# A Mamba block and a mixture of experts: gates in another bank, a neighbour batch's front moved, constant matmuls added, and a split last store

**Profile.** How to read it: one execution, slowest core, us unless ns; L and a number is a source line. 1 busy time by engine, 2 the same in 40 slices (tenths; PEclk the granted TensorE clock), 3 DMA queues, 4 the chain that set the end, 5 groups by cost and what they waited for, 6 DMA issues and landing times.

```text
span 389.2 us, 6828 instructions
## 1 busy us (share of the span) xinstructions
PE 360.5 (93%) x2275; PEld 321.3 (83%) x2275; DVE 260.1 (67%) x449; ACT 216.8 (56%) x539; POOL 196.2 (50%) x152
## 2 busy tenths in 40 slices
PE   4646688899999999999999999999999999999996
PEld 2333466688999988999999889989999999999995
DVE  3379987579998547799877566799864534354443
ACT  2667765657764426477543445485523346565662
POOL 0479996078995002389852002799730024445442
PEclk9659899899999999999999999999999999999999
DMA  7397870169622324886322125974231244233320
GB/s 232 114 319 253 252 229 7 47 177 315 202 83 81 83 57 111 247 308 183 113 81 81 54 92 149 325 220 145 90 83 56 67 131 144 82 85 91 100 56 27
DMA packets 30735, 54.20 MB, mean 139 GB/s; under 512 B 3282, under 2 KB 8564, under 8 KB 30708
## 3 DMA queue, kind: packets, MB, share of 16 engines
q1 hardware_dynamic: 30708, 53.86, 45.5%
HBM read 52.54 MB, written 1.31 MB: 138 GB/s over the span
## 4 chain that ended last, share of the span: by engine, by line
PE 82%; DVE 9%; DMA 3%; issue 3%; ACT 1%; POOL 1%; DVEq 0%; POOLq 0%; SPq 0%; ACTq 0%
PE acc L527 39%; PE z L546 12%; PE z L548 11%; PE z L547 11%; DVE dA L753 5%; DMA bt<-bc 2%; PE z L448 2%; PE dA L467 1%; DMA bc<-xd 1%; PE acc L436 1%; PE acc L532 1%; PE misc L484 1%; PE misc L458 1%; PE misc L479 1%; DVE ya L766 1%
## 5 line engine op out<-in xcount | busy, mean ns | idle before, releaser
L527 PE MATMUL acc<-hg,w 128*128 128x256 f32 x564 | 133.6, 379 | 0.3 <-DVE hg L853 0.3
L678 ACT ACTIVATE z<-z,par 128x256 f32<-128x256 f32 x188 | 76.0, 440 | 99.3 <-PE z L548 99.2
L905 POOL TENSOR_TENSOR bu<-bt,du 128x512 f32<-128x512 f32 x64 | 81.1, 1279 | 86.0 <-DMA bt<-bc 58.8
L546 PE MATMUL z<-xh,w1l 128*128 128x256 f32 (+1 forms) x376 | 119.0, 316 | 0.3 <-DVE xl L815 0.3
L527 PEld LDWEIGHTS acc<-hg,w 128*128 128x128 f32 x564 | 102.4, 190 | 11.6 <-DVE hg L853 0.5
L853 DVE TENSOR_TENSOR hg<-z,gt 128x512 f32<-128x512 f32 x88 | 60.5, 688 | 74.0 <-ACT z L678 73.1
L548 PE MATMUL z<-xh,w1h 128*128 128x256 f32 (+1 forms) x376 | 106.5, 283 | 0.0
L547 PE MATMUL z<-xl,w1h 128*128 128x256 f32 (+1 forms) x376 | 106.2, 283 | 0.0
L753 DVE TENSOR_TENSOR_SCAN dA<-dA,bu 128x512 f32<-128x512 f32 x64 | 78.2, 1222 | 9.9 <-POOL bu L905 9.4
L546 PEld LDWEIGHTS z<-xh,w1l 128*128 128x128 f32 x376 | 71.4, 190 | 6.7 <-issue 4.7
L547 PEld LDWEIGHTS z<-xl,w1h 128*128 128x128 f32 x376 | 71.0, 189 | 1.6
(11 more groups left out here) (112 smaller groups left out, 355.5 us busy)
## 6 DMA issues: line engine op xcount, KB each, us to landing
w<-in_w SPq DMA_DIRECT2D x92, 256.0 KB, 2.8
bt<-bc SPq DMA_DIRECT2D x32, 256.0 KB, 4.9
ct<-bc SPq DMA_DIRECT2D x32, 256.0 KB, 5.6
stage<-in_w SPq DMA_DIRECT2D x11, 512.0 KB, 6.4
gt<-gates SPq DMA_DIRECT2D x14, 128.0 KB
xr<-in_xr SPq DMA_DIRECT2D x4, 256.0 KB, 5.7
x<-in_xT SPq DMA_DIRECT2D x4, 256.0 KB, 4.3
out<-x SPq DMA_DIRECT2D x4, 256.0 KB, 4.7
```

The source lines that it names most:

```text
L527: mm = pe.matmul(acc[:, k, :], weights, h, start=t + k + n == 0, stop=last, skip_group_check=True)
L546: pe.matmul(z[p % ZB][:, i, :], w1l[:, t, one], xh_, start=k == 0, stop=False)
L678: ins = act.activation(z[p % ZB][:, i, :], z[p % ZB][:, i, :], ACT.Relu, bias=b1[:, t:t + 1])
L905: pool.tensor_tensor(bu[:, r, :].rearrange("p (j l) -> p j l", j=2), bt[:, c % BRING], du[:, k:k + 1, :].broadcast_to([P, 2, L]), ALU.mult ...
```

**Old kernel.**

| | us |
|---|---|
| median of 3 runs | 389.01 (388.66 to 389.68) |
| profiled execution, its own time | 390.97 |
| span of the profiled execution | 389.2 |
| TensorE matmuls busy | 360.5 (93%) |
| VectorE busy | 260.1 (67%) |
| ScalarE busy | 216.8 (56%) |
| GpSimd busy | 196.2 (50%) |
| mean granted TensorE clock | 0.968 |

**Reference program.**

```python
# per batch; DI = 256 channels, DS = 16 states, DR = 8, conv of 4 taps
x_in  = in_proj_w @ ctx                       # 256 x 256
u     = silu(conv4(x_in) + conv_b)
x_dbl = x_proj_w @ u                          # 40 rows: dt_lo (8), B (16), C (16)
delta = softplus(dt_proj_w @ dt_lo + dt_proj_b)
state = state * exp(delta * A) + delta * u * B[n]      # over 256 tokens, per state n
y     = (sum_n state_n * C[n] + D * u) * silu(layernorm(x))
x1    = x + y
xf    = layernorm(x1)
gates = top6 of softmax(xf @ router_w + router_b), renormalised
out   = x1 + sum_shared relu(xf @ w1 + b1) @ w2 / 2 + b2/2
           + sum_routed gate_e * relu(xf @ w1_e + b1_e) @ w2_e + gate_e * b2_e
```

**Modification.**

- HEAD and OPEN: 16 constant matmuls are new behind batch 0's in-projection, and other groups of them grow (6 to 8, 14 to 22, 8 to 13, 24 to 31). Batch 1's first tap, its sigmoid and u, x_proj (`xall`) and the copy of its result (`dtl`) stand earlier; x_proj now stands ahead of pair 0. The items of OPEN move up by one pair or stay.
- `spread` (batch 0's first gates, spread over partitions) goes to `acc` and no longer to `misc`; the wait for ScalarE's copy moves from `turn` to the new step `acc_free`, behind pair 2.
- `zmul` of batch 0 is done by GpSimd and no longer by VectorE; its operand is in SBUF (`ez`) and no longer in `misc`.
- In the last batch the output's second half is summed in bank `dA[0]`, the last pair's matmuls go half by half, and each half is added and stored by itself.

```diff
--- before.py
+++ after.py
@@ -73,28 +73,28 @@
 BEHIND = ("mean", "logits", "xall", "dt", "turn")
 
 
-HEAD = [(("warm", None, 11), 0), ("xin", 0), ("cv0", 0), (("taps", 1, KC), 0), (("warm", "conv_done", 6), 0), ("econv", 0), ("uclip", 0),
-        (("warm", "uclip_done", 6), 0), ("usig", 0), ("w1h", 0), ("w1l", 0), (("warm", "usig_done", 4), 0), ("u", 0), ("stats", 0), ("xall", 0),
+HEAD = [(("warm", None, 11), 0), ("xin", 0), (("warm", None, 16), 0), ("cv0", 0), (("taps", 1, KC), 0), (("warm", "conv_done", 6), 0), ("econv", 0), ("uclip", 0),
+        (("warm", "uclip_done", 8), 0), ("usig", 0), ("w1h", 0), ("w1l", 0), (("warm", "usig_done", 4), 0), ("u", 0), ("stats", 0), ("xall", 0),
         ("dtl", 0), ("w1h", 0), ("w1l", 0), ("dt", 0), ("sp", 0), ("over", 0), ("rs1", 0), ("w1h", 0), ("delta", 0), ("nb1", 0)]
 HEAD += [(("bu", 0, _k), 0) for _k in range(KD)]
 for _c in range(NC):
     HEAD += [(("decay", _c, _k), 0) for _k in range(KD)]
     HEAD += [(("bu", _c + 1, _k), 0) for _k in range(KD)] if _c + 1 < NC else []
     HEAD += [("w1l", 0)] if _c in (1, 3, 5, 6, 7) else []
-    HEAD += [(n, 0) for n in ((), (), ("zz",), ("ez1",), ("ez2",), ("ez3",), (), ())[_c]]
+    HEAD += [(n, 0) for n in ((), (), ("zz",), ("ez1",), ("ez2",), ("ez3",), ("zmul",), ())[_c]]
     HEAD += [("w1h", 0)] if _c in (1, 2, 4, 5) else []
     HEAD += [("xin", 1), ("cv0", 1)] if _c == NC - 1 else []
     for _k in range(KD):
         HEAD += [(("scan", _c, _k), 0), (("prod", _c, _k), 0)]
     HEAD += [(("sum", _c - 1), 0)] if _c else []
 HEAD += [("w1h", 0), ("w1l", 0), (("warm", None, 12), 0), (("sum", NC - 1), 0), ("w1h", 0), ("w1l", 0), ("w1h", 0), ("w1l", 0),
-         (("warm", None, 14), 0), ("w1h", 0), ("zmul", 0), ("x1", 0), ("mean", 0), (("warm", None, 8), 0), (("taps", 1, 2), 1),
-         ("centre", 0), ("sq", 0), ("w1l", 0), (("taps", 2, KC), 1), ("var", 0), ("w1h", 0), ("w1l", 0), ("r2", 0), ("econv", 1),
-         (("warm", None, 24), 0), ("norm", 0), ("uclip", 1), ("xh", 0), ("logits", 0), ("usig", 1), ("xl", 0), ("top", 0),
-         ("ex", 0), ("u", 1), ("gates", 0)]
-OPEN = [[("xall", 1), ("dtl", 1)],
-        [("dt", 1), ("sp", 1), ("over", 1), ("delta", 1)],
-        [("spread", 0), ("turn", 0)] +
+         (("taps", 1, 2), 1), (("warm", None, 22), 0), ("w1h", 0), ("x1", 0), ("mean", 0), (("warm", None, 13), 0), (("taps", 2, 3), 1),
+         ("centre", 0), ("sq", 0), ("w1l", 0), (("taps", 3, KC), 1), ("var", 0), ("econv", 1), ("uclip", 1), ("r2", 0),
+         (("warm", None, 31), 0), ("norm", 0), ("usig", 1), ("xh", 0), ("logits", 0), ("w1h", 0), ("w1l", 0), ("u", 1), ("xl", 0),
+         ("top", 0), ("ex", 0), ("xall", 1), ("gates", 0), ("dtl", 1)]
+OPEN = [[("dt", 1), ("sp", 1), ("over", 1), ("delta", 1)],
+        [("spread", 0), ("turn", 0)],
+        [("acc_free", 0)] +
         [(n, 1) for n in (("bu", 0, 0), ("decay", 0, 0), ("bu", 0, 1), ("decay", 0, 1), ("bu", 1, 0), ("scan", 0, 0), ("prod", 0, 0),
                           ("decay", 1, 0), ("bu", 1, 1), ("scan", 0, 1), ("prod", 0, 1), ("decay", 1, 1), ("scan", 1, 0),
                           ("prod", 1, 0), ("fold", 1, 0), "stats")]]
@@ -213,7 +213,7 @@
                                                                                         "dve_router_step"))
         act_front_step, act_z_step = sem("act_front_step"), sem("act_z_step")
         aexp_done, aneg_done, const_done = sem("aexp_done"), sem("aneg_done"), sem("const_done")
-        names = ["xin_done", "conv_done", "econv_done", "u_done", "xall_done", "dtl_done", "bc_spilled", "dt_done", "abs_done", "wide_done", "spread_done",
+        names = ["xin_done", "conv_done", "econv_done", "u_done", "xall_done", "dtl_done", "bc_spilled", "dt_done", "abs_done", "wide_done", "half_done", "half_added", "spread_done",
                  "v_done", "sp_done", "delta_done", "zz_done", "ez_done", "zmul_done", "bu_done", "da_ready",
                  "scan_done", "prod_done", "y_folded", "x1_done", "xs_done", "mean_done", "sq_done", "xc_done", "var_done", "r2_done",
                  "xh_done", "xl_done", "logits_done", "nm_done", "ex_done", "g34_done", "turned", "gates_done",
@@ -291,6 +291,13 @@
         def nth_split(b, p):
 
             return b * len(SPLIT) + sum(split(b, q) for q in range(p + 1))
+
+        def final_batch(b):
+            return type(b) is int and b == B - 1
+
+        def total(b, k):
+
+            return dA[0][:, 0, :] if k and final_batch(b) else acc[:, k, :]
 
         def first(b):
             return type(b) is int and b == 0
@@ -422,8 +429,11 @@
                             next_w2(b, p - SKEW)
                     elif b:
                         next_w2(b - 1, p - SKEW + NP)
-            store(B - 1)
-            eng.wait_ge(S["stored"], 16 * (B + 1))
+            eng.wait_ge(S["half_added"], 1)
+            eng.dma_start(out_d[:, 0, B - 1, :], x1[:, (B - 1) % 2, 0, :]).then_inc(S["stored"], 16)
+            eng.wait_ge(S["ot_done"], B + 1)
+            eng.dma_start(out_d[:, 1, B - 1, :], x1[:, (B - 1) % 2, 1, :]).then_inc(S["stored"], 16)
+            eng.wait_ge(S["stored"], 16 * (B + 2))
 
 
         @block.tensor
@@ -487,13 +497,13 @@
                     pe.wait_ge(S["wide_done"], 1)
                     for g in range(2):
                         for t in range(2):
-                            mm = pe.matmul(misc[:, g, t * P:(t + 1) * P], wide[:, t, g * P:(g + 1) * P], ident,
+                            mm = pe.matmul(acc[:, g, t * P:(t + 1) * P], wide[:, t, g * P:(g + 1) * P], ident,
                                            start=True, stop=True)
                     mm.then_inc(S["spread_done"], 1)
+                elif name == "acc_free":
+                    pe.wait_ge(ld_g[0], 32)
                 elif name == "turn":
                     pe.wait_ge(S["g34_done"], b + 1)
-                    if first(b):
-                        pe.wait_ge(ld_g[0], 32)
                     for t in range(2):
                         mm = pe.matmul(misc[0:NR + NSH, 1, t * P:(t + 1) * P], g34[:, t, :], ident, start=True, stop=True)
                     mm.then_inc(S["turned"], 1)
@@ -514,8 +524,11 @@
                     wait_w2(pe, b, p)
                 if p == 0:
                     pe.wait_ge(S["ot_done"], b + 1)
-                for i, t in enumerate(PAIRS[p]):
-                    for k in range(KD):
+                order = [(i, k) for i in range(len(PAIRS[p])) for k in range(KD)]
+                if final_batch(b) and p == NP - 1:
+                    order = [(i, k) for k in range(KD) for i in range(len(PAIRS[p]))]
+                for i, k in order:
+                        t = PAIRS[p][i]
                         one = slice(k * P, (k + 1) * P)
                         parts = [(w2[:, p % RING, i, one], hg[:, p % 4, i, :])]
                         if split(b, p):
@@ -524,12 +537,14 @@
                                      (hi, hh[:, p % SKEW, i, :])]
                         for n, (weights, h) in enumerate(parts):
                             last = p == NP - 1 and i + 1 == len(PAIRS[p]) and n + 1 == len(parts)
-                            mm = pe.matmul(acc[:, k, :], weights, h, start=t + k + n == 0, stop=last,
+                            mm = pe.matmul(total(b, k), weights, h, start=t + n == 0 and (k == 0 or final_batch(b)), stop=last,
                                            skip_group_check=True)
+                            if last and final_batch(b) and k == 0:
+                                mm.then_inc(S["half_done"], 1)
                 mm.then_inc(S["l2_done"], 1)
                 if p == B2_AT:
                     for k in range(KD):
-                        pe.matmul(acc[:, k, :], b2x[:, k * P:(k + 1) * P], gT[:], start=False, stop=False,
+                        pe.matmul(total(b, k), b2x[:, k * P:(k + 1) * P], gT[:], start=False, stop=False,
                                   skip_group_check=True)
 
             def pair(b, p, beside):
@@ -581,7 +596,7 @@
                     if first(b):
                         act.wait_ge(ld_early, 32)
                     else:
-                        act.wait_ge(S["ez_done"], b)
+                        act.wait_ge(S["zmul_done" if type(b) is int and b == 1 else "ez_done"], b)
                     act.wait_ge(S["xin_done"], b + 1)
                     for k in range(KD):
                         ins = act.activation(cv[:, k, :], xin(b)[:, k, :], ACT.Identity, scale=cw[:, k, KC - 1:KC],
@@ -648,7 +663,7 @@
                     zs.did(act.activation(ez[:], ez[:], ACT.Ln, bias=1.0))
                 elif name == "ez3":
                     zs.wait()
-                    act.activation(misc[:], ez[:], ACT.Exp, scale=-1.0).then_inc(S["ez_done"], 1)
+                    act.activation(ez[:] if first(b) else misc[:], ez[:], ACT.Exp, scale=-1.0).then_inc(S["ez_done"], 1)
                 elif name == "sq":
                     act.wait_ge(S["xc_done"], b + 1)
```

(13 more changed lines are left out.)

**Predicted.** TensorE was taken to bound the kernel from batch 1's first scans to the last sum, a serial chain through all engines before that. Head 1.2, start of pair 0 3.0 and end 0.5 sum to 4.7: 384.3 us, range 382.6 to 387.0.

**Effect.** The edit hardly moved the run time (-0.43%).

| | us |
|---|---|
| before, median of 22 runs | 389.12 (387.56 to 391.30) |
| changed, median of 22 runs | 388.33 (385.43 to 393.23) |
| ratio of changed to before | 0.9957, 95% interval 0.9938 to 0.9976 |
| profiled execution of the changed kernel, its own time | 385.43 |
| its span | 383.6 |

A forecast was written before the change was run, and what follows sets the result against it.

The forecast's parts named there:

- The step that failed: Start of pair 0: batch 1's x_proj, put ahead, ends about 3 us earlier and TensorE's queue shortens alike; 3.0 us counted.
- The head: Up to batch 0's scans: 16 new constant matmuls hold the clock, x_proj costs 0.93 us; about 1.4 us, 1.2 counted.
- The gates: TensorE's queue at pair 0: transposed gates no longer wait 1.04 us for the copy out of their bank.
- The end: Last add and store: add of one half about 0.43 us instead of 0.69, store half as large; 0.5 us.
- The rival named for a slower result: Clock falls under x_proj and pair 0, later weight splits hold pairs back; about 390.5 us, chance of slower 0.04.
- The product with z's gate on GpSimd: Batch 0's product, moved from VectorE, delays only weight splits that have slack; no size given.

**Why the prediction was wrong.**

The forecast was 384.3 us, 4.7 below the time before, in the range 382.6 to 387.0. Measured were 388.33: faster, as forecast, but by 0.4% and outside the range.

**Main cause.** The change moves VectorE's clip of batch 1's exponential (a minimum and an add on 128x512 elements, SBUF to SBUF) from behind the normalisation, where it cost 0.42 us, to just ahead of it. There it falls into a gapless row of GpSimd's weight splits of 2.3 us each, and in all five traces of this order with the clip in SBUF it ended 0.28 or 0.29 us behind the end of a split. In the execution of 385.43 us it got in at the boundary between two splits and took 1.45 us, with no harm. In that of 388.47 us it missed that boundary, took 3.65 us, and held the Newton steps of the layer norm behind it on VectorE from 60.90 to 62.94. TensorE then idled 2.43 us, its clock stood at 0.66 from 66 to 71 us, batch 1's x_proj (the product of 40 rows with u) took 1.86 us instead of 1.06, and pair 0 started 3.1 us later, as did the end. Of 34 executions of the changed kernel, 12 lie from 385.4 to 387.3 us like the first, 20 from 388.0 to 391.1 like the second (the upper cluster), and 2 above; one of each was profiled. With the clip's data in a PSUM bank and all else as changed, the clip took 0.70 us under a running split, and the kernel 385.54 us in four runs, none above 387.25, against 390.19 of before beside it (ratio 0.9885, 0.9852 to 0.9918). That is a gain of 4.65 between the medians, against the 4.7 forecast, and the closeness is in part luck: the 22 runs of before beside the changed kernel have a median of 389.12, and 385.54 is inside the forecast range but 1.2 above the 384.3.

**The step that failed** is the one that ordered the new start of pair 0. It counted 3.0 us for batch 1's x_proj ending earlier and TensorE's shorter queue, and so let the clip, sigmoid, u and x_proj of batch 1 stand at their earlier places with the durations of the trace before. The clip's duration did not move with it: 0.42 us was measured with GpSimd idle (its last split ended at 64.65, the clip started at 64.81). The trace before held the warning, as GpSimd was busy without a gap from 48.92 to 64.65, and the clip's new place lay in that stretch.

**Why the clip waits.** The Trainium skill, "SBUF — State Buffer", section "Who interferes with whom", says that VectorE instructions in a two-port performance mode (which a tensor_scalar can enter), or with two SBUF inputs against a GpSimd instruction that reads SBUF, share a port pair with GpSimd, and that whoever comes first holds it for the whole instruction. The traces agree: the clip (tensor_scalar, SBUF to SBUF) took up to 3.65 us, u and the low part of the split input, xl (two SBUF inputs each), took 2.60 and 2.29 us under splits when ScalarE's eleventh weight split was put later, and a tensor_scalar in PSUM kept 0.43 us under a running split. The port itself is the page's explanation; the runs show who waited and when.

**The head** (everything up to batch 0's first scan) was right in its mechanism. With the 16 new constant matmuls the clock was 1.00 from 9 to 13 us, batch 0's x_proj took 1.04 us and ended 1.74 us earlier (13.52 for 15.26), and the first scan started 1.73 us earlier (20.79 for 22.52). Forecast were 1.4 off the chain, 1.2 of it kept. With the old counts of constant matmuls in the changed order x_proj took 1.93 us again.

**The gates** no longer waited for the copy out of their bank (1.04 us of idle time gone), as forecast. **The end**, the split of the last add and store, was under-sized: from the start of the last add to the end of the span it is 0.95 us less (3.69 to 2.74), where 0.5 were forecast.

**The base was read from one trace of 390.97 us.** That is 1.96 us above the 389.01 from which the 4.7 were taken off, and the clock of 0.66 behind pair 0's start was counted as a cost of every execution. From that execution to the changed one of 385.43 us the gain is 5.54 us, more than forecast; from 389.01 it is 3.58, less. The times before lie in two groups that mostly go with the mean clock, near 388.2 and near 390.5; only upper ones were profiled, so it stays open whether that clock fall is what parts them. The constant matmuls alone, added to the kernel before, gave 387.42 us with all executions from 387.21 to 388.11. So they alone bring as much as the full change (ratios to before 0.9953 and 0.9957, intervals 0.9934 to 0.9972 and 0.9938 to 0.9976), and the rest of the change shows a gain beside them only with the clip out of GpSimd's way: ratio 0.9885.

**The rival named for a slower result** was a clock that falls under x_proj and pair 0, for 390.5. Part of it came true, as a consequence of the clip and not as a cause: in the execution of 388.47 us the clock was 1.00 until 66 us, behind the late clip and the idle TensorE, and fell then; it held in that of 385.43 us, and with the clip in PSUM it held.

**The product with z's gate on GpSimd** was forecast to delay only weight splits that have slack. This step failed too. In the execution of 385.43 us the product (1.23 us from 49.94) is itself on the chain of waits: a weight split, a load of weights and ScalarE's eleventh weight split follow it up to the squares of the layer norm. ScalarE's convolution of batch 1 waited 1.87 us for it as well. And it makes the row of splits that the clip meets 1.27 us longer. Put back on VectorE, it gave 387.26 us, with the clip at 0.88 us and seven of ten executions from 386.55 to 387.48; the clip also came 2.2 us later there, so the share of the shorter row is not shown.

**What to carry to other kernels.**

When an instruction of VectorE moves, look up what GpSimd does at its new place: here an instruction of 0.42 us on SBUF operands took 1.45 to 3.65 us beside GpSimd instructions of 2.3 us. Put such steps in PSUM, where the same clip took 0.70 us, or into a gap, and keep long GpSimd work out of the stretch where the chain goes through VectorE. If the times of a kernel lie in clusters, profile one execution of each before reasoning about the cause, and do not read a base from one trace whose own time lies off the median.

**What the runs showed of the hardware.**

- VectorE and GpSimd at the boundary between two back-to-back GpSimd instructions: with arrival times 0.1 us apart (59.27 and 59.37) VectorE once got in between (done at 60.72, and GpSimd's next split took 2.54 us instead of 2.34), and once had to wait through the next one (done at 63.02). With the fall of the clock behind it, one such turn parted the executions by 3.1 us.
- The wait hits tiny instructions too: the sign change of the two maxima of a token group (128x2 elements, SBUF to SBUF), 0.17 us in the trace before, took 1.45 us at 65.33 while GpSimd's last split ran from 64.93 to 66.76. It is on the chain of waits there: ScalarE's copy of x_proj's rows came behind it, and TensorE idled 0.47 us for that copy.
- Not every VectorE instruction on SBUF waits: two maxima searches (MAX8, one SBUF input of 128x32) took 0.19 and 0.18 us at 65.02 and 65.12 under that same split, as in the trace before with GpSimd idle.
- Constant matmuls in idle time narrowed the spread of the kernel before: 387.21 to 388.11 over 12 runs, against 387.48 to 390.47 over the 17 runs of before beside them.
